# A state-space stage begun in the feed-forward tail, with another order of its row work and without constant products

**Profile.** One profiled execution on the slowest core, in us unless ns is written; L12 is line 12 of the kernel. 1 busy time (PEld: TensorE's weight loads), 2 busy tenths in 40 slices (PEclk: granted clock), 3 DMA queues, 4 the chain that ended last, 5 costly groups with the idle time before them and its releaser, 6 DMA issues.

```text
span 1419.1 us, 28357 instructions
## 1 busy us (share of the span) xinstructions
PE 1354.0 (95%) x9982; PEld 1330.0 (94%) x9982; DVE 801.3 (56%) x2016; ACT 697.3 (49%) x1539; POOL 426.7 (30%) x406
## 2 busy tenths in 40 slices
PE   8999998999978997899999999999999999999997
PEld 8999998899968887899999999999999999999997
DVE  5678876788856876635435435435435435435432
ACT  4645554888846654435434434434435435434432
POOL 2366764211100477861111111111112111111111
PEclk9999999999999998999999999999999999999999
DMA  8960002000001223443312212202213202210100
GB/s 270 260 129 0 0 0 107 14 0 0 0 4 38 56 65 101 139 94 94 80 38 85 63 36 88 67 18 80 61 30 89 67 15 82 66 21 7 11 10 9
DMA packets 89391, 84.91 MB, mean 60 GB/s; under 512 B 39876, under 2 KB 80256, under 8 KB 89072
## 3 DMA queue, kind: packets, MB, share of 16 engines
q1 hardware_dynamic: 44496, 70.08, 16.2%
q0 software_dynamic: 44544, 13.22, 6.4%
q10 hardware_dynamic: 288, 0.79, 0.2%
HBM read 56.84 MB, written 32.56 MB: 63 GB/s over the span
## 4 chain that ended last, share of the span: by engine, by line
PE 59%; DVE 1%; issue 1%; ACT 0%; POOLq 0%; DVEq 0%
PE S L560 7%; PE S L561 7%; PE S L562 7%; PE O L914 7%; PE O L916 7%; PE O L915 7%; PE R L560 6%; PE R L562 6%; PE R L561 6%; PE X L838 1%; DVE hm L1595 0%; POOLq L91 0%; DVE mlo L1589 0%; PE X L780 0%; ACT L1169 0%
## 5 line engine op out<-in xcount | busy, mean ns | idle before, releaser
L1713 POOL DMA_INDIRECT out_h<-ys,tix x72 | 152.1, 2112 | 640.9 <-ACT ys L1159 400.6
L1595 DVE TENSOR_TENSOR hm<-gl,S 128x374 f32<-128x374 f32 (+1 forms) x144 | 78.3, 543 | 334.4 <-ACT gl L1169 334.4
L914 PE MATMUL O<-wohi,mhi 128*124 128x256 f32 (+3 forms) x792 | 226.2, 286 | 3.7 <-DVE wolo L1538 3.2
L915 PE MATMUL O<-wolo,mhi 128*124 128x256 f32 (+3 forms) x792 | 223.3, 282 | 0.0
L916 PE MATMUL O<-wohi,mlo 128*124 128x256 f32 (+3 forms) x792 | 223.2, 282 | 0.0
L560 PE MATMUL S<-gxhi,whi 128*128 128x374 f32 (+3 forms) x576 | 192.8, 335 | 8.7 <-issue 7.3
L562 PE MATMUL S<-gxhi,wlo 128*128 128x374 f32 (+3 forms) x576 | 192.5, 334 | 0.0
L561 PE MATMUL S<-gxlo,whi 128*128 128x374 f32 (+3 forms) x576 | 192.4, 334 | 0.0
L560 PE MATMUL R<-gxhi,whi 128*128 128x374 f32 (+1 forms) x480 | 160.3, 334 | 0.0
L561 PE MATMUL R<-gxlo,whi 128*128 128x374 f32 (+1 forms) x480 | 160.0, 333 | 0.0
L562 PE MATMUL R<-gxhi,wlo 128*128 128x374 f32 (+1 forms) x480 | 160.0, 333 | 0.0
(11 more groups left out here) (259 smaller groups left out, 3346.4 us busy)
## 6 DMA issues: line engine op xcount, KB each, us to landing
wst<-in_w SPq DMA_DIRECT2D x16, 1368.0 KB, 9.1
wost<-in_wo SPq DMA_DIRECT2D x8, 1280.0 KB
xrows<-wst SPq DMA_DIRECT2D x1, 9275.0 KB, 53.3
pst<-in_patches SPq DMA_DIRECT2D x7, 864.0 KB, 6.4
out_h<-h SPq DMA_DIRECT2D x16, 276.0 KB
gr<-xrows SPq DMA_DIRECT2D x16, 258.8 KB
gr<-xrows SPq DMA_DIRECT2D x24, 128.4 KB
gr<-xrows SPq DMA_DIRECT2D x8, 256.7 KB
```

Source lines behind the costliest of these rows:

```text
L914: nc.tensor.matmul(o, lh, wohi[0:hn, i, :], start=i == 0, stop=False)
L915: nc.tensor.matmul(o, lh, wolo[0:hn, i, :], start=False, stop=False)
L1595: nc.vector.tensor_tensor(hm[i % 2][0:hn, 0:n], gl[i % 2][0:hn, 0:n], banks((S, R)[i % 2], n, hn)[:, 1, :], ALU.mult).then_inc(s["hm_done" ...
L1713: pool.indirect_dma_start(out=out, out_offset=bass.IndirectOffsetOnAxis(tix[j][0:a, t:t + 1], 0), in_=ys[t][0:a, :], in_offset=None, bound ...
```

**Old kernel.**

| what | before |
|---|---|
| median of 3 runs (lowest, highest) | 1419.65 us (1418.59, 1420.05) |
| the profiled execution's own time | 1420.95 us |
| its span | 1419.1 us |
| TensorE busy | 1354.0 us, 95% |
| VectorE busy | 801.3 us, 56% |
| ScalarE busy | 697.3 us, 49% |
| GpSimd busy | 426.7 us, 30% |
| mean granted TensorE clock | 0.978 |

**Task.**

```python
h = h + ffn(layernorm(h), W1, b1, W2, b2)          # relu between two ternary products

# state-space layer, on x = layernorm(h)
x_proj = jnp.einsum('bld,nd->bln', x, B_w)
def step(h, u):
    h = A * h + u
    return (h, h)
_, hs = jax.lax.scan(step, h0, jnp.swapaxes(x_proj, 0, 1))
y = jnp.einsum('lbn,dn->bld', hs, C_w) + x * D_param
h = h + y

# mixture of experts, on x = layernorm(h), 8 groups of 552 tokens
logits = jnp.einsum('GSM,ME->GSE', x, router_w)
dispatch, combine = _gating_top2(logits, C)        # two experts a token, 140 slots a group and expert
expert_inputs = jnp.einsum('GSEC,GSM->EGCM', dispatch, x)
hidden = gelu(expert_inputs @ w0[E]) * (expert_inputs @ w1[E])
h = h + jnp.einsum('EGCM,GSEC->GSM', hidden @ wo[E], combine)
```

**Change tried.** The first chunk's state product, scan, splits and the second chunk's transposition are issued within the last chunk of the feed-forward stage. In the state-space stage each state product comes first and the next chunk's transposition behind it; row statistics, routing transposition, logits and expert choice come one chunk earlier. Both lengths of constant products (`STEADY_R`, `STEADY_S`) become 0. The first expert's rows are transposed before the last output product, and parts of the last groups' routing change place within expert 0. The core of the diff:

```diff
-        ROUTE, SCATTER, END = 6, 8, NCH + 6
+        ROUTE, FILLED = 6, 5
-        STEADY_R, STEADY_S = 6, 6
+        STEADY_R, STEADY_S = 0, 0
...
+            def state_in(c, u):
+
+                pe.wait_ge(s["lo_done"], c + 2 * NCH + 1)
+                if c:
+                    pe.wait_ge(s["s_scan"], c)
+                for k in range(KD):
+                    i = mm3(state_ps, bhi[:, k, :], blo[:, k, :], xhi[u][:, k, :], xlo[u][:, k, :],
+                            k == 0, k == KD - 1)
+                i.then_inc(s["s_ps"], 1)
...
                 if last:
+                    pe.wait_ge(s["f_relu"], c * KF + 5)
+                    state_in(0, 0)
                     for f in range(KF):
                         down(c, f)
                         if f == 0:
                             pe.wait_ge(s["res_added"], NCH + c - 1)
                             back_transpose(pe, NCH + c - 1, n + 1)
-                    pe.wait_ge(s["res_added"], NCH + c)
-                    back_transpose(pe, NCH + c, n + 1)
+                        if f == 5:
+                            pe.wait_ge(s["res_added"], NCH + c)
+                            ln_transpose(pe, n + 2)
...
             def ssm(c, u, half):
...
+                if c:
+                    state_in(c, u)
+                    if c == 1:
+                        back_transpose(pe, 2 * NCH - 1, n)
                         pe.wait_ge(s["res_added"], 2 * NCH)
-                    ln_transpose(pe, n + 1)
+                    if live(c, -1):
+                        ln_transpose(pe, n + 1)
                     state_out(c - 1, 1 - u)
...
-                    logits(c - 4, u)
                 if live(c, 3):
-                    router_transpose(c - 3, R, STEADY_R if c > 3 else 0)
-                pe.wait_ge(s["s_scan"], c + 1)
-                keep_streaming(S, STEADY_S)
+                    if u == 0 and live_group(g, 0):
+                        pe.wait_ge(s["rt"], g * RT_ALL + RT_TAKEN)
+                    logits(c - 3, 1 - u)
+                if live(c, 2):
+                    router_transpose(c - 2, R, STEADY_R if c >= FILLED else 0)
+                if c >= FILLED:
+                    pe.wait_ge(s["s_scan"], c + 1)
+                    keep_streaming(S, STEADY_S)
...
             pe.sem_inc(s["y_ps"], 1)
+            gx_transpose(0, 0, True)
             state_out(NCH - 1, 1)
-            logits(NCH - 4, 0)
-            router_transpose(NCH - 3)
-            pe.wait_ge(s["lo_done"], 3 * NCH)
-            gx_transpose(0, 0, True)
...
                 if last:
+                    result(NCH + c - 1, s["f_down"], c * KF, b2t)
+                    state_hi(0, 0)
                     state_rstd(0, slice(0, (NCH - 2) * TPC))
-                    result(NCH + c - 1, s["f_down"], c * KF, b2t)
+                    ln_hi(act, n + 2, 1)
                     result(NCH + c, s["f_down"], (c + 1) * KF, b2t)
...
+                if c:
+                    state_scan(c, u)
+                if live(c, 2):
+                    rows_nb(c - 2)
+                if live(c, 4):
+                    take_logits(c - 4)
+                if u == 1 and c >= ROUTE - 1:
+                    less_max((c - ROUTE + 1) // 2)
+                if c:
+                    state_lo(c, u)
...
                 if live(c, 1):
                     add_out(c - 1)
-                if live(c, 2):
-                    rows_stats(c - 2)
-                if live(c, -1):
+                    rows_stats(c - 1)
+                if c and live(c, -1):
                     ln_lo(dve, n + 1, 1 - u)
...
-            rows_nb(NCH - 3)
-            take_logits(NCH - 5)
-            less_max(LAST - 2)
-            add_out(NCH - 1)
-            rows_stats(NCH - 2)
-            choose(LAST - 2)
-            rows_nb(NCH - 2)
             take_logits(NCH - 4)
             gx_split(0, 0)
+            rows_nb(NCH - 2)
+            add_out(NCH - 1)
             rows_stats(NCH - 1)
+            choose(LAST - 2)
             rows_nb(NCH - 1)
...
                     if first and j == 0:
+                        take_counts(LAST - 1, late_before, late_counts)
+                        place(LAST - 1)
+                        less_max(LAST)
+                        choose(LAST)
                         take_counts(LAST, late_before, late_counts)
                         place(LAST)
```

More of the change, by code:

```diff
@@ L798, in ssm @@
                 n = c + 2 * NCH
-                if live(c, -1):
-                    pe.wait_ge(s["lo_done"], n + 1)
-                    if c < 2:
-                        pe.wait_ge(s["res_added"], 2 * NCH)
-                    ln_transpose(pe, n + 1)
[L805 to L812, removed]
-                    state_out(c - 1, 1 - u)
[L814 to L820, removed]
-                    logits(c - 4, u)
-                if live(c, 3):
-                    router_transpose(c - 3, R, STEADY_R if c > 3 else 0)
-                pe.wait_ge(s["s_scan"], c + 1)
-                keep_streaming(S, STEADY_S)
+                g = (c - ROUTE) // 2
+                if c:
+                    state_in(c, u)
+                    if c == 1:
+                        back_transpose(pe, 2 * NCH - 1, n)
+                        pe.wait_ge(s["res_added"], 2 * NCH)
+                    if live(c, -1):
+                        ln_transpose(pe, n + 1)
+                    state_out(c - 1, 1 - u)
+                if u == 0 and live_group(g, 0):
+                    pe.wait_ge(s["lg_taken"], c - 3)
+                    count_tokens(g)
+                if live(c, 3):
+                    if u == 0 and live_group(g, 0):
+                        pe.wait_ge(s["rt"], g * RT_ALL + RT_TAKEN)
[5 more added lines that the diff above has]
+                    keep_streaming(S, STEADY_S)
             pipeline(ssm, NCH)
@@ L853, in late @@
                     pe.wait_ge(s["rx_done"], NCH - 2)
+                    logits(NCH - 3, 1, late_logits)
                 elif i == 1:
-                    count_tokens(LAST - 2, late_before, late_counts)
-                    logits(NCH - 3, 1, late_logits)
                     pe.wait_ge(s["res_added"], 3 * NCH)
                     router_transpose(NCH - 2, O)
+                    count_tokens(LAST - 2, late_before, late_counts)
+                elif i == 2:
+                    logits(NCH - 2, 0, late_logits)
                 elif i == 3:
-                    logits(NCH - 2, 0, late_logits)
                     router_transpose(NCH - 1, O)
@@ L863, in late @@
                     logits(NCH - 1, 1, late_logits)
-                elif i == 6:
+                elif i == 8:
                     pe.wait_ge(s["rt"], (LAST - 2) * RT_ALL + RT_TAKEN)
@@ L897, in expert @@
                             pe.wait_ge(s["rx_done"], NCH)
-                        if first and j == 0 and t == 1:
+                        if first and j == 0 and t == 2:
                             pe.wait_ge(s["rt"], (LAST - 1) * RT_ALL + RT_TAKEN)
                             count_tokens(LAST, late_before, late_counts)
[L901 to L905, removed]
                         pe.wait_ge(s["y_sb"], q * ST + (ST, ST - 1, ST + 1)[t])
@@ L917, in expert @@
                         ins.then_inc(s["y_ps"], 1)
+                    if first:
+                        if j == 0:
+                            pe.wait_ge(s["rt"], LAST * RT_ALL + RT_TAKEN)
+                            pe.wait_ge(s["lg_taken"], NCH)
+                        next_rows()
             expert(0, False, True)
@@ L1020, in state_rstd, with state_hi @@
                 nc.scalar.activation(srstd[:, part], srstd[:, part], ACT.Exp, scale=-0.5).then_inc(s["srs_done"], 1)
+            def state_hi(c, u):
+                act.wait_ge(s["s_scan"], c + 1)
+                if c >= 2:
+                    act.wait_ge(s["so_ps"], c - 1)
+                nc.scalar.activation(shi[u][:], hs[u][:], ACT.Copy).then_inc(s["s_hi"], 1)
             def ffn(c, u, first, last):
@@ L1074, in ssm @@
                 n = c + 2 * NCH
+                if live(c, 2):
+                    rows_rstd(c - 2)
                 if live(c, 3):
[L1076 to L1090, removed]
+                    take_xf(c - 3, 1 - u)
+                if c:
+                    state_hi(c, u)
                 if live(c, -2):
                     state_norm_act(act, n + 2, c + 2)
+                if c and live(c, -1):
+                    act.wait_ge(s["so_ps"], c)
+                    ln_hi(act, n + 1, 1 - u)
+                if u == 1 and c >= ROUTE - 1:
+                    exp_logits((c - ROUTE + 1) // 2)
+                if live(c, 2):
+                    norm_rows(c - 2)
                 if c == 2:
                     state_rstd(1, slice((NCH - 2) * TPC, NTILE))
-                if c == 1:
                     act.wait_ge(s["w_load"], 32)
-                if 1 <= c <= 4:
-                    for i in range(3 * c - 3, min(3 * c, NH)):
-                        split_w(0, i)
+                if 2 <= c < 2 + NH:
```

(84 more changed lines are left out.)

**Outcome.** The edit cost 0.78% of the run time.

The changed kernel takes 1429.95 us (median; 1428.61 to 1436.92) against 1419.12 us before in the same comparison: a ratio of 1.0078, 95% interval 1.0056 to 1.0100, so some 11 us slower. The profiled execution took 1428.61 us, its span is 1426.8 us, and the mean granted TensorE clock fell from 0.978 to 0.962. TensorE's busy share is 95% in both (1354.0 and 1351.3 us), so this number tells nothing of the loss. These two traces do not test that reason; they agree as far as the same 95% stands beside spans 0.5% apart.

What follows compares the result with a forecast made beforehand. TensorE sets the pace around the change; without constant products VectorE's 7.0 us per chunk becomes the floor. Chunks 11, head 7 and end 6 sum to 24 us, 1419.65 to about 1396 us, range 1385 to 1412.

Steps and rivals of the forecast that it cites:

- 2.2 us of useless work: State-space stage: twelve constant products at 0.19 us each take 2.2 us of TensorE's time in a chunk.
- The step that failed: State-space chunk: without constant products TensorE needs about 5.6 us, VectorE's 7.0 us becomes the floor; 7.5 us taken.
- -11 us: State-space stage: 0.9 us saved in each of twelve chunks, 11 us in all.
- The 7.5 us: State-space stage: time taken for each chunk after the change, against 8.46 us before and a VectorE floor of 7.0 us.
- rival: State-space stage: lower clock, chunks about 10 us, +19 us, half the end gains lost, near 1430 us; any slower time 0.09.
- The ends: Head: first chunks' work moves into the feed-forward tail, 7 us; end: earlier transposition and split before first expert, 6 us.
- the second end: Last output product to first expert product: earlier transposition and split hide nearly all of 8.1 us; 6 us net.
- about 1 us: First expert: logits and transposition that move into it take back about 1 us of the gain at the stage's end.
- the GpSimd scatter would not bind: GpSimd scatter, busy 31.77 of 40 us, starts a chunk earlier and should not bind.

**Why the prediction was wrong.**

The forecast was 24 us faster, 1396 us; measured are 1429.95 us, 11 us slower. The main cause is the loss of the constant products, matmuls on constants that nobody reads: they were booked as 2.2 us of useless work in a chunk of the state-space stage, and they were what kept TensorE's clock up. With them alone put back into the changed kernel, the ratio to the kernel before went from 1.0078 to 0.9969 (1416.36 us), and the granted clock of 450 to 540 us from 0.71 to 0.87. With them alone taken out of the kernel before, in its old order, it took 1440.39 us, a ratio of 1.0142, at a clock of 0.67 where it had 0.94.

- The step that failed is this one: without the products TensorE needs about 5.6 us of a chunk, VectorE's 7.0 us becomes the floor, and a chunk takes 7.5 us. It took TensorE's remaining work at the speed that it had with the products there. At the lower level of the clock that work grows. In a chunk of its trace (500.76 to 510.44 us) a state product of six matmuls starts one every 0.23 us and not every 0.13, so it takes 1.5 us and not 0.85, and the output product 3.8 us and not 2.5. TensorE works through both in order in every chunk. The chunks went from 8.46 to 10.2 us instead of 7.5, and from the first output product to the last state product the trace shows 136.1 us and not 114.4: +21.7 us where -11 us stood. With the products back in the new order this stretch still took 120.7 and 124.9 us in two traces, so a part of the miss comes with the new order and not with the loss of the products.
- The 7.5 us were reached in single chunks only: with the products and the first expert's old inner order put back, a chunk at full clock took 7.50 us. Its neighbour, with a group's counting in it and a clock of 0.78, took 10.90, and nine chunks took 9.3 us each. The forecast took all twelve chunks alike.
- The prediction named a rival: a clock at its lower level through the stage, chunks of about 10 us, +19 us, and half of the gains at the ends lost, near 1430 us in all; to any slower time it gave 9%. Its chunk is what happened, 10.2 us. That the total came out at 1430 is in part luck: the ends gained more than forecast, not half of it, and the first expert lost 8.7 us that the rival did not have. That the clock was 0.96 with the products there said nothing of what it would be without them. The profile before held one hint, though a weak one, since TensorE was idle there for 7.30 us, which it is not within the stage: ahead of the first expert the granted clock fell to 0.50.

```profile
550.00:560.00 10.00, 5.26 (x17) 5.29 (x18) 4.22 (x16) 5.19 (x10) 7.99 (x7) 0.50 0.39 107
```

- The ends were forecast at -7 and -6 us (about 1 us lost again within the first expert counted in) and gave -10.1 and -11.3. Both mechanisms were right and undersized. The start of the first output product moved by 13.1 us, but 3.0 of these lay ahead of the change; from the first down product of the chunk before the last it is 18.9 to 19.0 us in all six traces of kernels with this head, and was 29.0. Some of the gain at the second end is row work that moved into the stage, where a chunk's logits now come one chunk earlier.
- The first expert was forecast to take back about 1 us and lost 8.7. The change transposes the next gathered rows behind the last down tile, so TensorE waits for their split three times, 5.8 us, and it waits 5.3 us for results whose buffer a late scatter-add holds. Together with the second end this gives -2.6 us where -6 stood. With the first expert's old inner order put back (rows transposed ahead of the last down tile, the last two groups placed among the up products) this stretch took 122.2 us, as before the change (122.5), and the kernel went from a ratio of 1.0078 to 1.0030. With only the rows' part put back it took 124.5 us, with only the placement 128.7; in neither was the kernel's time clear of that of the changed kernel.
- That the GpSimd scatter would not bind was half right: it never held the gathering of the first slot chunk, but its last row scatters, up to 624 us, stood ahead of the adds of the first results, and 5.3 us of TensorE's waiting hang on these.

With products and inner order both put back, and all the rest of the change kept, the kernel takes 1408.47 us, a ratio of 0.9915. So the parts meant to bring time do bring it, and two others gave it away. What stays open: even with the products back the new stage takes 120.7 to 124.9 us and not 114.4, at a clock of 0.87 and not 0.94. In the kernel of 1408.47 us, with 6.3 us above 114.4, the four longest chunks, in which a group is counted, take 10.0 to 11.1 us at a clock of 0.77 to 0.86; the four in which a group is counted before take 8.1 to 9.6 us, 5.8 less together. How much of that is row work that moved in, how much the longer chain and how much the clock was not isolated.

**What to carry to other kernels.**

Before you remove work that nobody reads from TensorE, ask what the granted clock of that stretch would be without it, and price the chain behind it at both levels; a share of busy time measured at one level doesn't hold at the other. Test such a removal by itself, in the old order: here one line alone cost 20 us in the old order, and in the bundled change its cost stood mixed with 21 us of gains. Where a transposition and split feed the next block, put other TensorE work between the transposition and the block's first product, not ahead of both: with it ahead of both, TensorE waited about 2 us for the split at each of three blocks.

**What the runs showed of the hardware.**

TensorE's clock can spend a good part of 90 us at its lower level although the engine is busy and no wait is long: the mean granted clock was 0.71 in the changed kernel, with TensorE busy for 82% and a longest wait of 3.2 us, and 0.67 in the old order without constant products, with 85% and 1.5 us. With the 168 constant products it was 0.87 in the new order and 0.94 in the old one. The mean of such a stretch lies between the two levels, 1.2 and 2.4 GHz, since the engine goes from one to the other within a chunk. In the changed kernel's chunk that starts at 500.76 us the state product ran at the lower level and the logits behind the output product at the upper:

```profile
500.76:502.28 1.52, 1.51 (x6) 1.52 (x7) 1.49 (x11) 0.42 (x1) 1.22 (x1) 0.50 0.36 101
...
506.91:508.20 1.29, 1.07 (x14) 0.98 (x12) 0.95 (x1) 1.09 (x3) 0.99 (x2) 1.00 0.17 54
```

The Trainium skill's page "TensorE: Matmul & The Clock Gate", section What's actually happening, says that the default is the throttled state and that activity releases it. These traces agree as far as they go: with the products a chunk of 7.50 us ran at full clock, and without them five neighbouring chunks of the old order ran at 0.66 or 0.67 and five of the new one at 0.66 to 0.86.
